# Inverse key sums as exp(-ln(x)) on ScalarE, and the projections reordered to K, Q, then V

**Trace summary.** How to read it: one execution, slowest core, us unless ns; L and a number is a source line. 1 busy time by engine, 2 the same in 40 slices (tenths; PEclk the granted TensorE clock), 3 DMA queues, 4 the chain that set the end, 5 groups by cost and what they waited for, 6 DMA issues and landing times.

```text
span 96.8 us, 1977 instructions
## 1 busy us (share of the span) xinstructions
PE 79.8 (82%) x484; PEld 67.3 (69%) x484; DVE 80.8 (83%) x333; ACT 59.0 (61%) x160; POOL 53.5 (55%) x102
## 2 busy tenths in 40 slices
PE   5995886867979999989968995999899999998000
PEld 4571524236769999979957994899799999997000
DVE  1079999999979999999999999999383773998980
ACT  3265168928873784099329833973899489396140
POOL 0032044054606806976797689748858958988200
PEclk9999999999999999999999999999999999999995
DMA  1899800038677088128803870486593497001012
GB/s 54 233 301 209 262 1 0 0 96 230 201 226 235 1 212 246 38 45 202 293 14 93 222 231 1 110 248 191 136 283 126 125 243 183 7 0 54 0 36 73
DMA packets 12619, 13.21 MB, mean 136 GB/s; under 512 B 1216, under 2 KB 8128, under 8 KB 12608
## 3 DMA queue, kind: packets, MB, share of 16 engines
q1 hardware_dynamic: 12320, 12.82, 47.0%
q10 hardware_dynamic: 288, 0.26, 1.2%
HBM read 12.03 MB, written 1.05 MB: 135 GB/s over the span
## 4 chain that ended last, share of the span: by engine, by line
DVE 63%; POOL 16%; issue 9%; PE 6%; ACT 3%; DVEq 0%; POOLq 0%
DVE k_inv L554 13%; DVE stats L586 8%; POOL rstd L885 4%; DVE var_eps L595 4%; DVE kv_sum L558 4%; DVE mv L591 4%; DVE y L657 4%; DVE y L663 3%; PE bank L290 3%; POOL b2w L897 3%; POOL x_b L906 2%; POOL zg L918 2%; DVE k_sum L549 2%; DVE exp L627 2%; DVE kv_gate L565 2%
## 5 line engine op out<-in xcount | busy, mean ns | idle before, releaser
L330 PE MATMUL bank<-x_t,w1b 128*128 128x256 f32 x128 | 30.8, 384 | 0.0
L885 POOL TENSOR_TENSOR rstd<-var_eps,neg_half 128x2 f32<-128x2 f32 x22 | 15.9, 723 | 25.6 <-DVE var_eps L595 25.5
L346 PE MATMUL bank<-w,h_t 128*128 128x128 f32 x240 | 29.2, 275 | 0.0
L346 PEld LDWEIGHTS bank<-w,h_t 128*128 128x128 f32 x240 | 28.8, 192 | 0.5
L464 ACT ACTIVATE h_t<-bank,w1b 128x256 f32<-128x256 f32 x64 | 25.5, 476 | 3.2 <-PE bank L330 3.0
L330 PEld LDWEIGHTS bank<-x_t,w1b 128*128 128x128 f32 x128 | 23.1, 190 | 2.5
L443 ACT ACTIVATE x<-res,shift,rstd 128x128 f32<-128x128 f32 x16 | 7.0, 486 | 12.9 <-POOL shift L888 12.9
L554 DVE RECIPROCAL k_inv<-k_sum 128x256 f32<-128x256 f32 x8 | 13.9, 1742 | 0.0
L879 POOL TENSOR_TENSOR kv<-k_exp,v_sb 128x256 f32<-128x256 f32 x8 | 5.8, 727 | 6.6 <-ACT v_sb L431 6.6
L275 PE MATMUL bank<-xt,wkvqc 128*128 128x512 f32 x18 | 8.5, 593 | 0.0
L300 PEld LDWEIGHTS bank<-wc_half,o_t 128*128 128x128 f32 x32 | 4.5, 191 | 5.5 <-DVE o_t L572 5.3
(11 more groups left out here) (64 smaller groups left out, 124.1 us busy)
## 6 DMA issues: line engine op xcount, KB each, us to landing
w1b<-in_w1b SPq DMA_DIRECT2D x16, 258.0 KB, 2.8
w<-in_w SPq DMA_DIRECT2D x16, 256.0 KB, 3.6
b<-in_b SPq DMA_DIRECT2D x16, 64.0 KB, 3.8
out<-fin SPq DMA_DIRECT2D x8, 128.0 KB, 2.1
xt<-in_xt SPq DMA_DIRECT2D x3, 256.0 KB, 4.9
x_tok<-in_x SPq DMA_DIRECT2D x1, 768.0 KB, 7.2
xt<-in_xt SPq DMA_DIRECT2D x2, 128.0 KB, 3.6
x_tok<-in_x SPq DMA_DIRECT2D x1, 256.0 KB, 4.6
```

Of the source, the lines that this page charges most:

```text
L330: mm = pe.matmul(h_ps[k][c // 2][:, (c % 2) * S:(c % 2 + 1) * S], w1b[s][:, c * D:(c + 1) * D], x1_t[b % R][:, :], start=True, stop=True)
L346: mm = pe.matmul(out_ps[b % 2][:, k * S + t * D:k * S + (t + 1) * D], h_t[k][:, c, t * 128:(t + 1) * 128], w2[s][:, c, :], start=(c == 0), ...
L885: nc.gpsimd.tensor_tensor(rstd[n][b % R][:, :], var_eps[n][b % R][:, :], neg_half[:, :], ALU.pow).then_inc(rstd_ok[n], 1)
```

**Timings so far.**

| engine | busy us | share of the span | instructions |
| --- | --- | --- | --- |
| PE, matmuls | 79.8 | 82% | 484 |
| DVE | 80.8 | 83% | 333 |
| ACT | 59.0 | 61% | 160 |
| POOL | 53.5 | 55% | 102 |

**Computes.**

```python
V = x @ Wv;  K = exp(x @ Wk);  Q = sigmoid(x @ Wq)
K_factor = cumsum(K, axis=1) + 1e-6
o = cumsum(K * V, axis=1) / K_factor * Q
x = layernorm(x + o @ Wc)
rw = softmax(x.mean(axis=1) @ Wr + br)              # one routing per batch: 8 experts
w, i = top_k(rw, 2);  w = softmax(w)
y = x + sum_k w_k * (gelu(x @ W1[i_k] + b1[i_k]) @ W2[i_k] + b2[i_k])   # 128 -> 512 -> 128
out = layernorm(y) * gamma + beta
```

**Modification.** For batches 2 to 7 the reciprocal on VectorE is replaced by two passes on ScalarE, Ln and then Exp with scale -1, over 512 columns (two batches) at a time. Batches 0 and 1 keep the reciprocal. The key sums of all batches get a place of their own in SBUF, and their scans, done for batches 4 to 7 in the head's end and the loop before, all stand in the head now. TensorE's head projects K and Q of the three groups first and V later. ScalarE's head has the exps and tanhs first, then a load of the table with the natural logarithm, then copies of V, the three inverted pairs and the load of the Gelu table. The order of some input DMAs is changed, and the 128x1 Gelu that loaded its table is gone.

```diff
 # SyncE: inputs
-                if g == 1:
+                if g == 2:
                     sp.dma_start(x_tok[:, 0:GB * NT, :], ...).then_inc(in_x[0], 16)
-                    (wr, rows, ident)
+            (ident, wr, rows)
 # TensorE: head
             project_k(1)
+            project_q(1)
             attn_out(0)
+            project_k(2)
+            project_q(2)
+            project_k(3)
+            project_q(3)
             project_v(1)
-            project_q(1)
-            project_k(2)
+            transpose_x1(0)
             project_v(2)
-            transpose_x1(0)
-            project_k(3)
             router(0)
             attn_out(1)
-            project_q(2)
             project_v(3)
             attn_out(2)
-            project_q(3)
             transpose_x1(1)
             up(0, 0, range(0, NF // 2))
 # ScalarE
+            def invert_pair(p):
+                cols = slice((p - GB + 1) * GS, (p - GB + 2) * GS)
+                act.wait_ge(k_sum_ok, (p - GB + 2) * GB)
+                nc.scalar.activation(k_ln[:, cols], k_sum[:, cols], ACT.Ln).then_inc(k_ln_ok, 1)
+                act.wait_ge(k_ln_ok, p - GB + 1)
+                nc.scalar.activation(k_inv[:, cols], k_ln[:, cols], ACT.Exp, scale=-1.0).then_inc(k_pair_inv_ok, 1)
...
-            for p in range(P - 2):
+            for p in range(GB):
                 exp_k(p)
                 copy_v(p)
                 tanh_q(p)
-            exp_k(P - 2)
-            norm1(0)
-            copy_v(P - 2)
+            for p in range(GB, P):
+                exp_k(p)
+                tanh_q(p)
+                if p == P - 2:
+                    norm1(0)
+            nc.scalar.preload_act_table_set("natural_log_exp_and_others")
+            copy_v(GB)
             evacuate_x1t(0)
-            exp_k(P - 1)
-            act.wait_ge(const_ok, 3)
-            nc.scalar.activation(gelu_warm[:, :], ones[:, 0:1], ACT.Gelu)
-            tanh_q(P - 2)
-            copy_v(P - 1)
+            invert_pair(GB)
+            copy_v(GB + 1)
             norm1(1)
-            tanh_q(P - 1)
+            invert_pair(GB + 1)
+            invert_pair(GB + 2)
+            nc.scalar.preload_act_table(ACT.Gelu)
             evacuate_x1t(1)
+            copy_v(GB + 2)
             router_tanh8(0)
             gelu(0, 0)
 # VectorE: head
             prepare_norm(0, 0)
+            sum_keys(3)
             gate_kv(1)
             invert_keys(1)
             attend(1)
-            invert_keys(2)
+            sum_keys(4)
+            sum_keys(5)
             dve.wait_ge(in_small, 48)
             add_br(0)
             sum_kv(2)
             sort_logits(0)
+            gate_kv(2)
+            find_experts(0)
             add_x(1)
-            find_experts(0)
+            below_top(0)
             tile_stats(0, res1[1], 1, res1_ok)
-            gate_kv(2)
             aggregate(0, 1)
-            below_top(0)
+            sum_keys(6)
             prepare_norm(0, 1)
+            sum_keys(7)
             attend(2)
             sum_kv(3)
-            sum_keys(3)
...
-            sum_keys(4)
...
-            invert_keys(3)
             attend(3)
 # VectorE: loop over the batches
-                if 0 < b and far < B:
-                    sum_keys(far)
...
-                if far < B:
-                    invert_keys(far)
```

More of the change, by code:

```diff
@@ L56, in attention_free_moe_block @@
         ones = sb("ones", [128, S])
-        gelu_warm = sb("gelu_warm", [128, 1])
         sqrt_warm = sb("sqrt_warm", [128, 1])
@@ L68, in attention_free_moe_block @@
         q_tanh = sb("q_tanh", [D, B * S])
-        k_sum = [sb(f"k_sum{p}", [D, S]) for p in range(R)]
-        k_inv = [sb(f"k_inv{p}", [D, S]) for p in range(R)]
+        k_sum = sb("k_sum", [D, B * S])
+        k_ln = sb("k_ln", [D, B * S])
+        k_inv = sb("k_inv", [D, B * S])
         kv = [sb(f"kv{p}", [D, S]) for p in range(R)]
@@ L149, in attention_free_moe_block @@
         k_inv_ok = sem("k_inv_ok")
+        k_ln_ok = sem("k_ln_ok")
+        k_pair_inv_ok = sem("k_pair_inv_ok")
         kv_ok = sem("kv_ok")
@@ L216, in _ @@
                              ).then_inc(in_xt[pieces(GB * g) - 1], 16)
-                if g == 1:
+                if g == 2:
                     sp.dma_start(x_tok[:, 0:GB * NT, :], x_d[0:GB].rearrange("b (j t) d -> t (b j) d", t=128)).then_inc(in_x[0], 16)
-                    sp.dma_start(wr[:, :], wr_d).then_inc(in_small, 16)
-                    sp.dma_start(rows[:, :], rows_d.partition_broadcast(128)).then_inc(in_small, 16)
-                    sp.dma_start(ident[:, :], ident_d).then_inc(in_small, 16)
+            sp.dma_start(ident[:, :], ident_d).then_inc(in_small, 16)
+            sp.dma_start(wr[:, :], wr_d).then_inc(in_small, 16)
+            sp.dma_start(rows[:, :], rows_d.partition_broadcast(128)).then_inc(in_small, 16)
             sp.dma_start(x_tok[:, GB * NT:, :], x_d[GB:].rearrange("b (j t) d -> t (b j) d", t=128)).then_inc(in_x[1], 16)
@@ L548, in sum_keys @@
                 dve.wait_ge(k_exp_ok, pieces(b))
-                nc.vector.tensor_tensor_scan(k_sum[b % R][:, :], ones[:, :], cols(k_exp, b), ATTN_EPS, ALU.mult,
+                nc.vector.tensor_tensor_scan(cols(k_sum, b), ones[:, :], cols(k_exp, b), ATTN_EPS, ALU.mult,
                                              ALU.add).then_inc(k_sum_ok, 1)
@@ L553, in invert_keys @@
                 dve.wait_ge(k_sum_ok, b + 1)
-                nc.vector.reciprocal(k_inv[b % R][:, :], k_sum[b % R][:, :]).then_inc(k_inv_ok, 1)
+                nc.vector.reciprocal(cols(k_inv, b), cols(k_sum, b)).then_inc(k_inv_ok, 1)
             def sum_kv(b):
@@ L570, in attend @@
                 dve.wait_ge(kv_gate_ok, b + 1)
-                dve.wait_ge(k_inv_ok, b + 1)
-                nc.vector.tensor_tensor(o_t[b % R][:, :], kv_gate[b % R][:, :], k_inv[b % R][:, :],
+                if b < GB:
+                    dve.wait_ge(k_inv_ok, b + 1)
+                else:
+                    dve.wait_ge(k_pair_inv_ok, pieces(b) - GB)
+                nc.vector.tensor_tensor(o_t[b % R][:, :], kv_gate[b % R][:, :], cols(k_inv, b),
                                         ALU.mult).then_inc(o_t_ok, 1)
```

**After the run.** Run time went up by 4.9%.

The changed kernel takes 103.78 us (median of 4 runs, 103.1 to 104.11), beside 98.91 us for the kernel before on the same chip: a ratio of 1.049 (95% interval 1.044 to 1.054). It is slower, and by more than was forecast. The span of the profiled execution goes from 96.8 to 102.2 us; that execution took 103.99 us.

The account below looks back on a forecast made before the run. VectorE was taken to set the pace from 28 us, TensorE close behind, with at most 3.7 us to win. Head losses 2.6 + 3.7 less 3.2 won gave +3.1 us, less a little: 101.6 us, between 99.4 and 103.0.

Parts of the forecast that it names:

- the bound: Loop: VectorE sets the pace, TensorE close behind; only TensorE's waits for normalised x come back, at most 3.7 us.
- the head's slip up to the first Gelu: Head: x_t of batch 0 comes 2.6 us later, then two pairs and the Gelu load add 3.7 us.
- the first 2.6 us: ScalarE's head: x_t of batch 0, behind four more items, comes some 2.6 us later; its router matmul slips too.
- what the loop gives back: Loop: TensorE's waits for normalised x come back, counted as 3.2 us because one of five lies before 27.93.
- The way to the other side: Head: pairs run in ScalarE's waits, only 2.6 us is lost, all 3.7 us come back; end at 97.6 us.

**Why the prediction was right on the direction and wrong on the size.**

**The main cause.** The kernel became slower, 103.78 us for 98.91, because the new work and the new order delay the head by more than the loop gives back: TensorE's first down projection (the second matmul of an expert) starts 7.78 us later, and from there to the last one 2.35 us are won. ScalarE's first Gelu, which it waits for, comes 6.63 us late. Of these, 3.23 us lie between the first norm of batch 1 and that Gelu, where the passes that replace the reciprocals and a second table load were put, although ScalarE had waited 4.05 us just before that norm. With the same passes and the same load moved into that wait (and two key sums moved with them on VectorE), the kernel took 100.56 us.

The other 3.40 us lie ahead of that norm and come with the new order of projections and key sums: with the reciprocals back on VectorE and no pass on ScalarE the norm was as late (24.47 us, 24.84 in the changed kernel, 21.44 before), and the kernel took 101.64 us.

The second cause is TensorE's clock. TensorE stood waiting in the head, 1.94, 3.23 and 1.75 us at a time, its granted clock was 0.50 from about 20.8 us until past 34 us, and the up matmuls of batch 0 (an expert's first matmuls) took 4.84 us in place of 2.84. With matmuls on ones in those waits and nothing else changed, the kernel took 101.45 us. With the passes in ScalarE's wait and the matmuls on ones together it took 98.46, against 98.59 for the kernel before. So the place of the passes and the clock account for the loss in time; 2.14 us of the head's delay remain, and the loop's 2.31 us pay for them. The passes in the old order of projections were not run.

**Right: the bound.** It was said that the loop goes at VectorE's pace with TensorE close behind, and that of the reciprocals taken from VectorE only TensorE's waiting time comes back. From the first to the last down projection the kernel went from 59.30 to 56.95 us, although VectorE lost about 9.0 us of work there. The 10.5 us of the forecast are six reciprocals, but two of them (at 15.89 and 25.06 us) had stood in the head; four reciprocals of 1.74 and three key sums of 0.66 us left the loop.

**Right in size, in part by luck: the head's slip up to the first Gelu.** The forecast was 2.6 us for x_t of batch 0 (the transposed x, which the router reads) behind an exponential, a tanh, a table load and a copy, and 3.7 us for two pairs and a load behind the norm of batch 1: 6.3 us. By the rows the first four items come to 3.1 us, or 2.5 without the copy of V that stood ahead of x_t before too; x_t came 2.89 us later (15.76 to 18.65). The first Gelu moved by 6.63 us (23.71 to 30.34), 3.40 up to that norm and 3.23 behind it. About 0.45 lies ahead of anything that the change reorders on ScalarE, in the first exponential (5.25 to 5.70), which started between 5.00 and 5.70 in the traces of all these kernels.

**Wrong: the cause of the first 2.6 us.** It was put down to the late x_t and the router behind it. In the new order with the reciprocals on VectorE, copying x_t early gained nothing (102.23 us, 101.64 with x_t late): VectorE was held by its own list, two key sums moved up among it, and by K times V, whose V is copied late. With V early too it was 101.20, and the norm came 1.28 us earlier. In the changed kernel the router's logits and K times V were ready within 0.1 us of each other (19.68 and 19.6 us). The size was right only because several lists were late by about the same; what makes up the rest of the norm's delay was not tried.

**Wrong: the term that was missing.** This is the step of the sum that failed first: the forecast let the first down projection slip by as much as the first Gelu, 6.3 us, and had no term for TensorE's clock. It saw waits that TensorE would get, but priced them as waiting alone. The first down projection slipped by 7.78 us where the Gelu slipped by 6.63, because the twelve up matmuls between them took 4.84 us in place of 2.84; part of these 2.00 us was regained behind them, where TensorE had waited 0.49 us for o_t (the attention's output) before and now does not wait. With the clock held by matmuls on ones the kernel took 101.45 us, beside the 101.6 forecast. Even there two errors cancel: the head lost 5.56 us in place of 6.3, and the loop gave back 2.34 in place of 3.2.

**Wrong: what the loop gives back.** 3.2 us were counted, 2.35 came. With the reciprocals back on VectorE and only the new order kept, the loop already won 1.35 us (57.95 for 59.30), so taking the reciprocals away added 1.00. TensorE still waits 0.60 and 0.68 us for the normalised x, at 57.83 and 66.64 us. The chain that ended last has moved from VectorE (63% to 30% of the span) to GpSimd (16% to 30%). In that chain one output y of VectorE follows the other by way of ScalarE and GpSimd in 8.82 us (58.99 to 67.81 us), about as long as TensorE takes from one of these transposes to the next, 8.81 us. That this path sets the pace there is read from the chain; no run shortened it. The sum is then +7.78 - 2.35 = +5.43 us of span, in place of +6.3 - 3.2 = +3.1.

**The way to the other side.** The forecast said that the kernel would end at 97.6 us if the pairs ran while ScalarE waits anyway. That kernel was built by order alone and took 100.56 us; its up matmuls took 4.18 us, again at the low clock. With the clock held it took 98.46: its head lost 2.14 us (2.6 forecast), but its loop gave back 2.31 and not 3.7.

**What to carry to other kernels.**

Work taken from a bottleneck engine and given to an idler one costs by the place in that engine's list where it lands: look for a wait in the list (4.05 us here) and put the work ahead of it, not behind (3.2 us here). Price a reordering that comes with it by itself: here the new order alone cost 2.97 us. When a change makes TensorE wait in a head that was tight, price the matmuls that follow at the low clock too; 17 matmuls on ones in the waits bought back 2.3 us here. And work removed from the busiest engine is worth only its lead over the next one: here 9.0 us left VectorE in the loop, and the loop won 2.35, of which 1.00 came with the reciprocals.

**What the runs showed of the hardware that was not expected.**

The granted clock fell to 0.50 during the head and stayed there while matmuls ran again: in the changed kernel four up matmuls at 26.25 took 1.91 us (1.03 before). Moving work ahead could lengthen the stay, as with V projected early (4.63 us for the twelve up matmuls, 3.94 without).

A table load took 1.28 us, and the next instruction started as it ended: 16.88 + 1.28 = 18.16, the copy of V at 18.17. The Trainium skill, "ScalarE: Activation LUTs", section "What ACT_TABLE_LOAD costs", gives about 1283 ns for the load, with which the trace agrees, and a drain of about 1380 ns more for a switch, which this trace does not show: the tanh before it had started at 16.28 and taken 0.58, and the load began at 16.88.

Small VectorE instructions were drawn out until a large one on GpSimd ended. VectorE's timeline in the loop of the changed kernel:

```profile
59.91 0.74 DVE L657 SCALAR_TENSOR_TENSOR dp<-exp,isum 128x1 f32<-128x1 f32 x1
...
62.64 0.65 DVE L611 TENSOR_SCALAR var_eps<-mv 128x2 f32<-128x2 f32 x1
```

and GpSimd's in the same stretch:

```profile
59.91 0.73 POOL L892 TENSOR_TENSOR kv<-k_exp,v_sb 128x256 f32<-128x256 f32 x1
...
62.53 0.73 POOL L925 TENSOR_TENSOR x_beta<-x,rows 128x256 f32<-128x256 f32 x1
```

One element per partition took 0.74 us, where the same instruction took 0.21 in the kernel before, and ended with GpSimd's (60.65 and 60.64 us); the two elements at 62.64 ended at 63.29, beside GpSimd's 63.26. This was not new: in the kernel before, var_eps at 47.20 us took 0.65 beside GpSimd's x_beta (47.10, 0.73). The Trainium skill, "GPSIMD Engine Reference", section "Specifications", says that GpSimd shares its SBUF interfaces with VectorE, with contention for some of VectorE's instructions; these rows agree with it.

VectorE's busy time in one turn of the loop, between the transposes of batches 5 and 6 on TensorE, was 9.34 of 9.37 us before (51.20 to 60.57 us) and 8.06 of 8.81 after (57.83 to 66.64). That is 1.28 us less, though a reciprocal of 1.74 and a key sum of 0.66 were taken out of the turn. Some small instructions took longer after the change (dp 0.74 for 0.21, den 0.56 for 0.15 on the mean of two turns) and one shorter (exp 0.24 for 0.62). That the drawn-out instructions are all of the rest was not tried.
